# Laying out the pairs of a long convolution with the summed index innermost

## What was changed

The order of a block's 64 pairs is turned from `(i j)` to `(j i)`. The two broadcasting views exchange their axes, so that the products on GpSimd and the products with the query on VectorE write and read the new order, and the sum over `i` reads `Z` without a transposed view. The number of instructions, their sizes and their waits stay.

```diff
         def over_j(ap):
+            return ap.unsqueeze(2).broadcast_to([P, LT * B, HEAD, HEAD])
+
+        def over_i(ap):
             return ap.unsqueeze(3).broadcast_to([P, LT * B, HEAD, HEAD])
 
-        def over_i(ap):
-            return ap.unsqueeze(2).broadcast_to([P, LT * B, HEAD, HEAD])
-
         def pairs(ap):
-            return ap.rearrange("p (a i j) -> p a i j", i=HEAD, j=HEAD)
+            return ap.rearrange("p (a j i) -> p a j i", i=HEAD, j=HEAD)
@@
                 def sums(h, u):
                     dve.wait_ge(s_z[a], h + 1)
-                    dve.tensor_reduce(head(OT, h), pairs(Z[:, u, :]).rearrange("p a i j -> p a j i"), AX.X,
+                    dve.tensor_reduce(head(OT, h), pairs(Z[:, u, :]), AX.X,
                                       ALU.add).then_inc(s_red[a], 1)
```

## What the kernel has to compute

```python
# layer 0: heads H = 16, num_heads = 8 rows in a head, L = 256
kv = vr[:, :, :, None, :] * x2r[:, :, None, :, :]            # b h i j l
y = irfft(rfft(kv, n=2*L) * rfft(k, n=2*L)[None, :, None, None, :], n=2*L)[..., :L]
y = y + kv * skip
out = jnp.einsum('bhijl,bhil->bhjl', y, x1r)
# layer 1
kv = jnp.einsum('bhil,bhjl->bijhl', k_, v_)
y = irfft(rfft(kv, n=2*L) * kernel_f, n=2*L)[..., :L]
out = y + kv * D[None, None, None, :, None]
out = jnp.einsum('bijhl,bhil->bjhl', out, q_)
```

## The kernel as it stood

| | before |
|---|---|
| median of three timed runs | 537.62 us (537.36 to 541.45) |
| span of the profiled execution | 533.5 us |
| mean granted TensorE clock, profiled execution | 0.978 |
| TensorE (PE) busy | 486.8 us, 91% |
| VectorE (DVE) busy | 342.9 us, 64% |
| GpSimd (POOL) busy | 186.1 us, 35% |
| ScalarE (ACT) busy | 168.0 us, 31% |
| share of the closing chain: PE / DVE | 65% / 15% |

### Profiler output for the unedited kernel

One profiled execution on the slowest core, in us unless ns is written; L12 is line 12 of the kernel. 1 busy time (PEld: TensorE's weight loads), 2 busy tenths in 40 slices (PEclk: granted clock), 3 DMA queues, 4 the chain that ended last, 5 costly groups with the idle time before them and its releaser, 6 DMA issues.

```text
span 533.5 us, 6828 instructions
## 1 busy us (share of the span) xinstructions
PE 486.8 (91%) x1928; PEld 332.7 (62%) x1934; DVE 342.9 (64%) x484; ACT 168.0 (31%) x324; POOL 186.1 (35%) x203
## 2 busy tenths in 40 slices
PE   5949996989999889948899999999999999999995
PEld 2513333444566344316677888888888888888884
DVE  3789998432222559996857666566666666665655
ACT  3400002412332130104734434444444334344432
POOL 4547603181112797605303223223132232232220
PEclk9979999998999999997999999999999999999999
DMA  7468500021232302410063443343343433533412
GB/s 223 141 205 274 196 10 1 1 98 50 89 100 77 109 15 52 102 39 0 6 149 92 121 138 111 95 138 91 115 135 77 132 118 88 138 107 100 138 39 80
DMA packets 29404, 53.20 MB, mean 100 GB/s; under 512 B 4173, under 2 KB 17517, under 8 KB 29390
## 3 DMA queue, kind: packets, MB, share of 16 engines
q1 hardware_dynamic: 19776, 38.94, 25.9%
q10 hardware_dynamic: 8126, 10.03, 5.8%
q0 software_dynamic: 1488, 4.07, 2.2%
HBM read 46.70 MB, written 6.32 MB: 99 GB/s over the span
## 4 chain that ended last, share of the span: by engine, by line
PE 65%; DVE 15%; issue 7%; POOL 3%; DMA 2%; ACT 2%; DVEq 0%; POOLq 0%; ACTq 0%
PE PS L1359 16%; PE PS L1360 16%; PE PS L1361 16%; PE PS L1272 5%; DVE Z L814 5%; DVE OT L819 3%; PE PS L1290 2%; PE PS L1167 2%; PE PS L1168 2%; PE PS L1169 1%; POOL xsort L468 1%; DVE X L801 1%; POOL XS L491 1%; DVE stt L761 1%; DVE X L844 1%
## 5 line engine op out<-in xcount | busy, mean ns | idle before, releaser
L505 POOL TENSOR_TENSOR WL<-WR,WH 128x512 fp32r<-128x512 f32 x64 | 70.5, 1103 | 196.0 <-ACT WH L663 195.9
L1359 PE MATMUL PS<-XH,WH 128*128 128x512 f32 x256 | 99.8, 390 | 0.0
L1360 PE MATMUL PS<-XL,WH 128*128 128x512 f32 x256 | 99.6, 389 | 0.0
L1361 PE MATMUL PS<-XH,WL 128*128 128x512 f32 x256 | 99.6, 389 | 0.0
L698 ACT ACTIVATE HI<-TK 128x512 fp32r<-128x512 f32 x64 | 40.4, 632 | 111.3 <-DVE TK L1032 109.3
L1032 DVE TENSOR_TENSOR TK<-SI,WB 128x512 f32<-128x512 f32 x64 | 70.9, 1110 | 6.4
L1037 DVE TENSOR_TENSOR LO<-TK,HI 128x512 fp32r<-128x512 f32 x64 | 44.4, 694 | 46.1 <-ACT HI L698 45.8
L1026 DVE TENSOR_TENSOR SI<-SI,PS 128x512 f32<-128x512 f32 x64 | 44.0, 688 | 44.9 <-ACT SI L691 43.1
L819 DVE TENSOR_REDUCE OT<-Z 128x128 f32<-128x1024 f32 (+1 forms) x32 | 63.9, 2004 | 0.1
L1359 PEld LDWEIGHTS PS<-XH,WH 128*128 128x128 f32 x256 | 48.0, 188 | 10.2 <-POOL WL L505 0.3
L1361 PEld LDWEIGHTS PS<-XH,WL 128*128 128x128 f32 x256 | 48.1, 188 | 10.1
(11 more groups left out here) (155 smaller groups left out, 611.2 us busy)
## 6 DMA issues: line engine op xcount, KB each, us to landing
WB<-wtok SPq DMA_DIRECT2D x64, 256.0 KB, 4.3
WR<-w SPq DMA_DIRECT2D x32, 384.0 KB, 3.1
GU<-gu ACTq DMA_DIRECT2D x8, 512.0 KB, 6.0
TW<-kp SPq DMA_DIRECT2D x16, 128.0 KB, 5.5
DN<-dn ACTq DMA_DIRECT2D x8, 256.0 KB, 6.3
TW<-kp1d SPq DMA_DIRECT2D x16, 128.0 KB, 2.9
xsort<-zero ACTq DMA_DIRECT2D x1, 1920.0 KB, 9.9
XB<-xsort SPq DMA_DIRECT2D x15, 128.0 KB, 2.1
```

What stands on the lines that cost most here:

```text
L505: pool.tensor_tensor(WL[:, u, w], WR[:, u, w], WH[:, u, w].bitcast(F32), ALU.subtract).then_inc(s_wl[part], 1)
L1359: pe.matmul(dst, high, xh, start=start, stop=False)
L1360: pe.matmul(dst, high, xl, start=False, stop=False)
L1361: return pe.matmul(dst, low, xh, start=False, stop=stop)
```

## Forecast, written ahead of the run

VectorE was taken to bound both convolutions at 3.06 us a head, TensorE at 2.58 afterwards. Gains of 8.9 and 12.5 us, put together as 21, took 537.6 to 516.5 us; predicted 517, range 511 to 525 (8 in 10).

## Measured

The kernel now needs 3.8% less time.

The kernel with the turned pairs takes 516.82 us (median of four runs, 515.15 to 518.47) against 537.49 us before, run beside it: a ratio of 0.9616, with a 95% interval of 0.9571 to 0.9660. The profiled execution took 515.15 us with a span of 513.4 us, against a span of 533.5 us before.

A forecast was written before the change was run, and what follows sets the result against it.

The forecast's parts named there:

- The sum without a step takes about 1.22 us: VectorE's sum over Z in both convolutions: 1024 elements read without a step would take about 1.22 us instead of 2.00.
- The products keep their durations: Products on GpSimd and VectorE write the same number of elements, so their durations were left as they were.
- the slower outcome: Sum stays at 2.00 us and 32 query products cost 0.4 us more each: about 550 us; slower by over 1%, chance 0.03.
- The pace goes to TensorE: Both convolutions: VectorE needs about 2.28 us a head, TensorE 2.58 sets the pace; not all of 0.78 us is gained.
- 2.4 us for the last product and sum behind the last matmul: End of the first convolution: 2.4 us added after the heads at TensorE's pace for the last product and sum.
- 8.9: First convolution: 76.0 instead of 84.9 us, 8.9 us less.
- 12.5 us from the second convolution: Second convolution: end at 229.4 us on VectorE alone, against 241.9 us, 12.5 us less.
- the forecast's end: Second convolution: matmuls end at 226.8 us, product and sum at 229.2; VectorE alone gives 229.4 us.
- The work behind moves up whole: Both convolutions' ends lie on the chain, so the work behind them starts earlier by the full gain.
- Together 21 us, so 516.5 us: Whole kernel: both convolutions' gains together 21 us, taken from 537.6 us, give 516.5 us.

## Review

### Why the prediction was right in its mechanism and its total, and where its terms were off

The main cause of the 20.7 us is that VectorE's sum over `i` no longer reads Z in SBUF with a step of eight elements. Its median duration fell from 2002 to 1209 ns over the 32 heads, and with it the limit of both convolutions passed from VectorE (3.05 us a head) to TensorE (2.58 us a head).

- *The sum without a step takes about 1.22 us, estimated from contiguous sums of 64 and 256 elements.* Right: 1.209 us. With the steps set by hand to one, two, four, eight and sixteen elements the same sum took 1.21, 1.22, 1.98, 2.01 and 1.87 us. The step is the cause, and of the steps run it costs from four fp32 elements (16 bytes) on.
- *The products keep their durations, since only the place of the repeat changes.* Right: VectorE's at 1.225 us, GpSimd's at 1.947 and 1.892 us. The forecast of the slower outcome, with query products 0.4 us dearer and the sum unchanged, did not happen in either part. With KV left in the old order and the step moved to the product's read of PSUM the kernel took 516.71 us, so nothing of the gain comes from turning KV; with the step moved to the write of Z the product took 2.0 us and the kernel 534.09 us.
- *The pace goes to TensorE, so only part of the 0.79 us a head is paid out.* Right: with half of every sum removed as well (0.68 us were left of each) the time stayed, 517.61 us, and VectorE waited 22.0 us for matmuls instead of 5.1.
- *2.4 us for the last product and sum behind the last matmul.* This term was mis-sized: it measured 3.3 us (first convolution: last matmul done at 73.66, last sum at 76.99 us). VectorE's program has the sum of the fifteenth head ahead of the product of the sixteenth, which so began at 74.52 and not at 73.7 us. The estimate also left out the 16 warm-up matmuls behind the convolution (on a constant, result unread), 3.45 us long, which alone would hold the next transposes to about the same moment: with half of every sum removed the last sum was done 1.5 us ahead of them, and the time stayed. So the first convolution gave 7.9 us and not 8.9.
- *12.5 us from the second convolution.* It gave 10.2. The tail was 3.3 us here too, 0.7 us beyond what the forecast's end left for it; and the first head was convolved at a mean granted clock of 0.62 instead of 1.00, in 4.5 instead of 2.85 us, another 1.65 us. The forecast had taken over the clock of the kernel before. The traces of the kernel after and of its four variants all have 0.62 to 0.65 there, even the one with a stepped write of Z, which is nearly as slow as the kernel before; just ahead of this head they ran at 0.98 to 1.00, where the kernel before had 0.83. Whether the kernel before always has it the other way round, its one trace does not tell.
- *The work behind moves up whole.* Not quite: the stretch between the convolutions became 2.7 us shorter and the stretch behind the second 0.8 us longer, with the same work. The 2.7 us are two pieces at another granted clock: the first matmuls of the mixture took 6.22 us at 0.73 before and 4.53 us at 1.00 after, and the last piece ahead of the second convolution 9.86 us at 0.83 and 8.74 us at 1.00. The first of these is luck of the profiled executions: the same eight matmuls, 5.41 us before and 3.71 us after, took 4.73 us in the kernel that has the step on its read of PSUM and the same time as the kernel after. The 0.8 us were not followed up. These two shifts, 1.9 us in the forecast's favour, made up more than half of the 3.3 us by which the convolutions (18.1 us) fell short of the forecast 21.4 us.
- *Together 21 us, so 516.5 us.* The terms add up to 21.4 us, and 537.6 - 21 is 516.6. That the total, 516.8 us against the predicted 517, came out better than its terms is luck in part: the gains of both convolutions had been put too high, and a higher granted clock between them, which the forecast had not reckoned with, gave more than half of that back.

The first point can be set beside a rule. The Trainium skill (SBUF — State Buffer, Specifications) says that SBUF lines have 16 bytes and want at least two hits for full bandwidth; the trace agrees, 1.22 us at a step of 8 bytes and 1.98 us at 16. The same page (Door 1: The DMA port swizzle) counts a stride of four fp32 elements as still free; here a sum with a step of four elements took 1.98 us, as slow as with eight (2.01 us), and the measurement decides.

### What to carry to other kernels

When a VectorE instruction on fp32 takes clearly more than its size at the rate of its contiguous neighbours in the same trace, look at the step of its SBUF operands: turn the layout so that the innermost step is at most two elements, and if a step can't be avoided put it on a read of PSUM, which was free here (1.225 us with a step of eight and without), not on a write to SBUF, which cost as much as the read (2.00 us). Count the gain only down to the next engine's pace, here 0.47 us a head (3.05 less 2.58) of the 0.79 us that the sum became shorter. For the end of a stage, follow the program order of its last two rounds and any filler work on the other engine: here they made a tail of 3.3 us where 2.4 had been forecast.

### What the runs showed of the hardware that was not expected

- The cost of the step has one jump and no slope: 1.21 us at 4 bytes and 1.22 us at 8, 1.98 us at 16, 2.01 us at 32, and 1.87 us at 64 bytes, for 1024 fp32 elements on each partition.
- Writing SBUF with a step of 32 bytes slowed VectorE's product from 1.22 to 2.00 us; reading PSUM with the same step left it at 1.225 us.
- TensorE's granted clock in one and the same piece of work differed from trace to trace: the first eight matmuls of the mixture took 3.71 to 5.41 us in the six traces, and their stretch had a clock of 1.00 in the kernel after and of 0.73 in the kernel before.
